# Layer norm ahead of the gates, second half of the batch: variance on all partitions by one product, Newton step on whole rows

## The chip, the cores and the metric

One Trainium2 chip, the kernel on all 8 of its cores. Each core computes 4 of the 32 batches by itself; no core waits for another. The metric is the device time of the slowest core in microseconds (us).

## The reference

Input x is (32, 375, 128). Three stages, each with its residual sum:

```python
h = tok(x)                                  # depthwise exponential filter of 128 taps: 375 -> 248 positions
h = h + attn(_layernorm(h))                 # gated long convolution by DFTs, 384 channels
h = h + ffn(_layernorm(h))                  # 8 experts, top 2, 128 -> 512 -> 128

def _layernorm(x, axis=-1, eps=1e-05):
    m = jnp.mean(x, axis=axis, keepdims=True)
    v = jnp.var(x, axis=axis, keepdims=True)
    return (x - m) / jnp.sqrt(v + eps)

def ffn(x):
    gates = softmax(x @ Wg + bg)
    topv, topi = top_k(gates, 2); topv = topv / sum(topv)
    combine = sum(one_hot(topi) * topv)
    hidden = relu(x @ W1[e] + b1[e]);  eout = hidden @ W2[e] + b2[e]
    return sum over e of combine[e] * eout[e]
```

The change concerns the second `_layernorm`, the one ahead of ffn. What it feeds is the gate product and the up products of all experts.

## The kernel before

Everything is laid out with the 128 features on the partitions. A core's 4 batches are two halves, t = 0 and t = 1, of 2 batches each: 2 x 248 = 496 positions, the columns (TOK) of one PSUM bank. Products are made exact enough by parts: an operand is split into a high part (rounded to float32r) and a low part, and three float32r products stand for one float32 product. A few products (centring, variance, spreading) are plain float32 and appear as two records each.

The whole order is written out by hand, one instruction stream for each engine, with semaphores between them. Nothing is reordered: an instruction that waits holds all that stand behind it on its engine.

The second half of the run is the expert loop: for t in 0, 1 and for k in 0 to 31, one step is `up(t, k)` (three products, from the normalised tokens hl3 to one 128-row part of an expert's hidden layer, lines 803, 804, 807) and `down` of the step four earlier (three products, from hid_hi and hid_lo to the expert's output, lines 825, 826, 847). Beside each step:
- ScalarE: `hidden(j)` (L1095) reads the up product from PSUM with bias and relu into hid, then `hidden_hi(j - 1)` (L1101) copies it to hid_hi. hidden(j) waits until hid_lo(j - 3) is written, since there are three hid buffers. up(k) waits for hidden(k - 2), since there are two PSUM banks.
- VectorE: `hid_lo(j)` (L1474) is hid less hid_hi, both in SBUF. After every fourth step `scale(t, e)` (L1440) takes an expert's output out of PSUM, with b2 and the routing weight.
- GpSimd: `add(t, e)` (L487) adds that to h2; in t = 0, for the first four experts, it also splits the weights of a later expert (`split_w2`, w_hi L437 and w_lo L439).

The normalisation for t = 1 is laid between the steps of t = 0, as are the attention's last product and the gates. In order: prep_att(1) at k = 14, prep_xc(1) at k = 19 (a centring product with a 128x128 matrix, L690), prep_sq at ScalarE's k = 20 (its square sq2 and a copy xc2), prep_var(1) at k = 22, prep_rstd(1) on ScalarE at k = 23 and on VectorE at k = 22, prep_rb(1) at k = 26, prep_xn(1) on VectorE at k = 25, prep_hi(1) on ScalarE at k = 28, prep_lo(1) on VectorE at k = 27, prep_gate(1) at k = 30, then the routing (prep_top, prep_index, prep_comb, prep_turn). The same names with t = 0 stand ahead of the expert loop.

The variance goes through a narrow form: four products with one column each put it on 124 partitions x 4 (AT, which is bank 7), ScalarE takes Ln and Exp of 124x4 (L1040, L1042), VectorE does one Newton step there in four operations (L1334 to L1339), spreads the result over a diagonal (L1193), and a product with a matrix of ones (L702) brings it back to all partitions as a row of 496 in PSUM, where prep_xn (L1346) multiplies it with xc2.

Of the kernel before, what the change touches and what calls it, by code (L numbers as in the profile page):

```python
# [53 lines left out]
def build(nc, x, start, lagw, uv, uv_first, wo, rows, w1, w2, lag_dft, fwd_parts, inv_parts, out):  # L54
    comb_dram = nc.dram_tensor("comb_dram", [T, NE * GROUPS, HALF], F32).ap()

    with ExitStack() as ctx:
        def sem(name):
            return ctx.enter_context(nc.semaphore(name))
# [9 lines left out]
        start_sb = sb("start_sb", [P, C_END])  # L69
        wo_sb = sb("wo_sb", [P, MC, P])  # L70
        centre = sb("centre", [P, P])
        ident = sb("ident", [P, P])
        mean_pad = sb("mean_pad", [P, RMS_ROWS[0] + 1])
        mean_col = mean_pad[:, RMS_ROWS[0]:RMS_ROWS[0] + 1]
# [169 lines left out]
        xc2_mm, sq2_done, xc2_done, var2 = sem("xc2_mm"), sem("sq2_done"), sem("xc2_done"), sem("var2")  # L244
        rs2_log, rs2_exp, rs2_steps = sem("rs2_log"), sem("rs2_exp"), sem("rs2_steps")
        spread2, rb2 = sem("spread2"), sem("rb2")
        xn2_done, hi2, lo2 = sem("xn2_done"), sem("hi2"), sem("lo2")
        gate_mm, lg_high, lg_done, gap_done, gap_exp = (
            sem(n) for n in ("gate_mm", "lg_high", "lg_done", "gap_done", "gap_exp"))
# [105 lines left out]
        def _(pool):  # L355
# [45 lines left out]
            for rows_of in (slice(0, EVEN_ROWS), slice(EVEN_ROWS, HALF)):  # L401
# [14 lines left out]
            pool.wait_ge(gate_done, 1)  # L416
            pool.tensor_tensor(gate_hl[:, 1], start_sb[:, C_WG:C_WG + NE], gate_hl[:, 0].bitcast(F32), ALU.subtract
                               ).then_inc(gate_done, 1)

            def low_w1(p):  # L420

# [74 lines left out]
        def _(pe):  # L496
# [195 lines left out]
            def prep_var(t):  # L692
                pe.wait_ge(sq2_done, t + 1)
                pe.wait_ge(xc2_done, t + 1)
                for q in range(GROUPS):
                    mm = pe.matmul(AT[0:HALF, q:q + 1], sq2[:, HALF * q:HALF * q + HALF], mean_col,
                                   start=True, stop=True)
                mm.then_inc(var2, 1)

            def prep_rb(t):  # L700
                pe.wait_ge(spread2, t + 1)
                pe.matmul(AT[:, 0:TOK], ones[:], spread[t][0:HALF].rearrange("p g l -> p (g l)"),  # L702
                          start=True, stop=True).then_inc(rb2, 1)
# [146 lines left out]
            for t in range(T):  # L850
                for k in range(NE * FC):
                    if t == 0:
                        if k == 1:
                            prep_gate(0)
                        if 3 <= k < 3 + MC:
                            inverse(3, 1, k - 3)
                        if k == 14:
                            prep_att(1)
                        if k == 19:
                            prep_xc(1)  # L860
                        if k == 22:
                            prep_var(1)
                        if k == 26:
                            prep_rb(1)
                        if k == 30:
                            prep_gate(1)
                    elif k == 3:
                        prep_turn(1)
                    up(t, k)
                    if t == 0 and k == 4:  # L870
                        prep_turn(0)
                    j = NE * FC * t + k
                    if LAG <= j < MORE:
                        down((j - LAG) // (NE * FC), (j - LAG) % (NE * FC))
                    elif j > MORE:
                        down(t, k - LAG - 1)
# [4 lines left out]
        def _(act):  # L881
# [155 lines left out]
            def prep_rstd(t):  # L1037

                act.wait_ge(var2, t + 1)
                act.activation(rs_l[:], AT[0:HALF, 0:GROUPS], ACT.Ln, bias=eps_col[0:HALF]).then_inc(rs2_log, 1)  # L1040
                act.wait_ge(rs2_log, t + 1)
                act.activation(rs_y[:], rs_l[:], ACT.Exp, scale=-0.5).then_inc(rs2_exp, 1)  # L1042

            def prep_hi(t):
                act.wait_ge(xn2_done, t + 1)
                act.activation(hl3[t][:, 0], xn2[:], ACT.Copy).then_inc(hi2, 1)
# [56 lines left out]
            for t in range(T):  # L1103
                for k in range(NE * FC):
                    if t == 0:
                        if k == 2:
                            prep_exp(0)
                        if k == 20:
                            prep_sq(1)
                        if k == 23:  # L1110
                            prep_rstd(1)
                        if k == 28:
                            prep_hi(1)
                    elif k == 0:
                        prep_exp(1)

                    j = NE * FC * t + k
                    hidden(j)
                    if j > 0:
                        hidden_hi(j - 1)  # L1120
# [3 lines left out]
        def _(dve):  # L1124
# [218 lines left out]
            def prep_xn(t):  # L1343
                dve.wait_ge(rb2, t + 1)
                dve.wait_ge(xc2_done, t + 1)
                dve.tensor_tensor(xn2[:], AT[:, 0:TOK], xc2[:], ALU.mult).then_inc(xn2_done, 1)  # L1346

            def prep_lo(t):
                dve.wait_ge(hi2, t + 1)
                dve.tensor_tensor(hl3[t][:, 1], xn2[:], hl3[t][:, 0].bitcast(F32), ALU.subtract).then_inc(lo2, 1)  # L1350
# [92 lines left out]
            for t in range(T):  # L1443
                for k in range(NE * FC):
                    if t == 0:
                        if k == 0:
                            prep_top(0)
                            prep_index(0)
                        if k == 1:
                            prep_comb(0)  # L1450
                        if k == 2:
                            prep_turn(0)
                        if 9 <= k < 9 + MC:
                            gated(1, k - 9)
                        if k == 15:
                            prep_h2(1)
                        if k == 22:
                            prep_rstd(1)
                        if k == 25:
                            prep_xn(1)  # L1460
                        if k == 27:
                            prep_lo(1)
                        if k == 29:
                            prep_top(1)
                            prep_index(1)
                        if k == 31:
                            prep_comb(1)
                    elif k == 2:
                        prep_turn(1)
                    j = NE * FC * t + k  # L1470
                    dve.wait_ge(hid_h, j + 1)
                    if j >= NR:
                        dve.wait_ge(down_mm, j - NR + 1)
                    dve.tensor_tensor(hid_lo[k % NR][:], hid[j % NH][:], hid_hi[k % NR][:].bitcast(F32), ALU.subtract  # L1474
                                      ).then_inc(hid_l, 1)
                    if k == 7:
                        scale(t, 0)
                    elif k % FC == 3:
                        if k > 7 and j < STEPS - 1:
                            scale(t, k // FC - 1)  # L1480
                        elif t > 0 and k == 3:
                            scale(t - 1, NE - 1)
                    elif j == STEPS - 2:
                        scale(t, NE - 2)
# [88 lines left out]
```

## Time and profile before

| what | value |
|---|---|
| runs before, all | 168.96, 165.78, 168.99 us, median 168.96 |
| the profiled execution | 165.26 us |
| its span on the slowest core (core 7) | 163.5 us |
| spans of all cores | 162.8 to 163.5 us |
| TensorE matmul busy | 156.6 us, 96% of the span, 798 instructions |
| VectorE busy | 125.3 us, 77%, 255 |
| ScalarE busy | 128.6 us, 79%, 235 |
| GpSimd busy | 72.2 us, 44%, 82 |

Busy time is an average over stages. Starts and durations of neighbouring instructions overlap somewhat, since the engines are pipelined: the distance from one start to the next is what an instruction costs its engine. Times in the rows are us from the start of the span.

### The profile page before, as it was taken

How to read it: one execution, taken by the hardware profiler on the slowest of the kernel's cores; microseconds unless marked ns; L12 is line 12 of the kernel's file. 1: busy time of each engine (PE TensorE's matmuls, PEld its weight loads, DVE VectorE, ACT ScalarE, POOL GpSimd, SP SyncE). 2: the span in 40 equal slices, each digit the busy share in tenths (PEclk: the TensorE clock that was granted, in tenths of full speed). 3: DMA queues.
4: the chain of work that ended last, by engine and by line, in shares of the span. 5: the costliest groups of instructions: out<-in, count | busy, mean ns of one | idle time of the engine just before them, and what ended most of it. 6: DMA issues, size and time to landing. Idle time of an engine off the chain costs nothing.

```text
span 163.5 us, 2563 instructions; the slowest of 8 cores (162.8 to 163.5 us)
## 1 busy us (share of the span) xinstructions
PE 156.6 (96%) x798; PEld 129.7 (79%) x798; DVE 125.3 (77%) x255; ACT 128.6 (79%) x235; POOL 72.2 (44%) x82
## 2 busy tenths in 40 slices
PE   7899999999999999899999999999999999999990
PEld 7546798989996888688868788788888888888890
DVE  6996788997999994945973847988985767587673
ACT  3975789999997457868847798696888888999950
POOL 7961614518294953300765548323213431344241
PEclk9999999999999999999999999999999999999997
DMA  3896899980166688716600000000008900000001
GB/s 58 217 238 137 225 262 262 267 169 15 17 113 105 193 181 165 128 55 267 181 4 0 2 0 0 0 0 4 0 16 232 286 30 4 4 0 0 0 0 62
DMA packets 5667, 15.93 MB, mean 97 GB/s; under 512 B 1179, under 2 KB 2338, under 8 KB 5398
## 3 DMA queue, kind: packets, MB, share of 16 engines
q1 hardware_dynamic: 4434, 11.15, 23.4%
q0 software_dynamic: 1216, 4.62, 15.7%
q8 instruction: 6, 0.10, 0.2%
q14 instruction: 7, 0.06, 0.1%
q10 hardware_dynamic: 4, 0.00, 0.0%
HBM read 15.23 MB, written 0.54 MB: 96 GB/s over the span
## 4 chain that ended last, share of the span: by engine, by line
PE 81%; DVE 9%; issue 2%; ACT 2%; POOL 2%; DMA 1%; DVEq 0%
PE ps L826 9%; PE ps L825 9%; PE ps L803 8%; PE ps L807 8%; PE ps L804 8%; PE ps L847 8%; PE ps L685 3%; PE ps L499 3%; PE ps L500 3%; PE ps L501 3%; PE ps L671 3%; PE ps L672 2%; PE ps L673 2%; DVE ys L1300 2%; DVE sc L1178 1%
## 5 line engine op out<-in xcount | busy, mean ns | idle before, releaser
L1474 DVE TENSOR_TENSOR hid_lo<-hid,hid_hi 128x496 fp32r<-128x496 f32 x64 | 48.4, 758 | 23.9 <-ACT hid_hi L1101 23.5
L1095 ACT ACTIVATE hid<-ps,start_sb 128x496 f32<-128x496 f32 x64 | 43.2, 674 | 14.8 <-PE ps L807 12.8
L487 POOL TENSOR_TENSOR h<-h,scaled 128x496 f32<-128x496 f32 x15 | 25.4, 1695 | 58.3 <-DVE scaled L1440 58.3
L1101 ACT ACTIVATE hid_hi<-hid 128x496 fp32r<-128x496 f32 x64 | 39.1, 611 | 0.5
L803 PE MATMUL ps<-hl,w_hi 128*128 128x496 f32 x64 | 26.2, 410 | 0.0
L825 PE MATMUL ps<-hid_hi,w_hi 128*128 128x496 f32 (+1 forms) x68 | 25.5, 375 | 0.0
L826 PE MATMUL ps<-hid_hi,w_lo 128*128 128x496 f32 (+1 forms) x68 | 25.4, 374 | 0.0
L807 PE MATMUL ps<-hl,w_hi 128*128 128x496 f32 x64 | 25.0, 390 | 0.0
L804 PE MATMUL ps<-hl,w_lo 128*128 128x496 f32 x64 | 24.7, 387 | 0.0
L847 PE MATMUL ps<-hid_lo,w_hi 128*128 128x496 f32 x60 | 23.2, 386 | 0.0
L671 PE MATMUL ps<-inv_hl,y_hi 124*128 124x248 f32 x48 | 14.5, 302 | 0.6 <-POOL y_lo L453 0.6
L825 PEld LDWEIGHTS ps<-hid_hi,w_hi 128*128 128x128 f32 x68 | 12.8, 188 | 2.4
L826 PEld LDWEIGHTS ps<-hid_hi,w_lo 128*128 128x128 f32 x68 | 12.8, 188 | 2.3
L803 PEld LDWEIGHTS ps<-hl,w_hi 128*128 128x128 f32 x64 | 12.0, 188 | 2.8 <-issue 0.5
L807 PEld LDWEIGHTS ps<-hl,w_hi 128*128 128x128 f32 x64 | 12.0, 187 | 2.7 <-DVE hl L1350 0.4
L804 PEld LDWEIGHTS ps<-hl,w_lo 128*128 128x128 f32 x64 | 12.0, 188 | 2.6 <-issue 0.7
L672 PE MATMUL ps<-inv_hl,y_hi 124*128 124x248 f32 x48 | 13.3, 278 | 0.0
L673 PE MATMUL ps<-inv_hl,y_lo 124*128 124x248 f32 x48 | 13.3, 277 | 0.0
L847 PEld LDWEIGHTS ps<-hid_lo,w_hi 128*128 128x128 f32 x60 | 11.3, 188 | 2.2
L1440 DVE SCALAR_TENSOR_TENSOR scaled<-ps,start_sb,cb 128x496 f32<-128x496 f32 x15 | 10.9, 728 | 0.0
L671 PEld LDWEIGHTS ps<-inv_hl,y_hi 124*128 124x128 f32 x48 | 9.0, 188 | 1.9 <-POOL y_lo L453 1.3
L453 POOL TENSOR_TENSOR y_lo<-ys,y_hi 124x768 fp32r<-124x768 f32 x4 | 7.6, 1908 | 5.4 <-ACT y_hi L1028 4.3
(209 smaller groups left out, 316.7 us busy)
## 6 DMA issues: line engine op xcount, KB each, us to landing
cb<-comb_dram SPq DMA_DIRECT2D x8, 496.0 KB, 7.4
w_lo<-w POOLq DMA_DIRECT2D x6, 512.0 KB, 5.6
w_raw<-w SPq DMA_DIRECT2D x4, 512.0 KB, 7.3
w_raw<-w SPq DMA_DIRECT2D x2, 1024.0 KB, 5.3
inv_hl<-inv_parts POOLq DMA_DIRECT2D x1, 868.0 KB, 6.5
xt<-x_t SPq DMA_DIRECT2D x2, 375.0 KB, 5.4
lag_table<-lag_dft SPq DMA_DIRECT2D x1, 434.0 KB
fwd_hl<-fwd_parts POOLq DMA_DIRECT2D x1, 434.0 KB, 4.2
```

Of the source, the lines that this page charges most:

```text
L487: pool.tensor_tensor(h2[t][:], h2[t][:], scaled[e % 2][:], ALU.add).then_inc(added, 1)
L671: pe.matmul(o, yh, hi, start=m == 0, stop=False, skip_group_check=True)
L672: pe.matmul(o, yh, lo, start=False, stop=False, skip_group_check=True)
L803: pe.matmul(o, w1_hi[:, e, w], hl3[t][:, 0], start=True, stop=False)
L804: pe.matmul(o, w1_lo[:, e, w], hl3[t][:, 0], start=False, stop=False)
L807: pe.matmul(o, w1_hi[:, e, w], hl3[t][:, 1], start=False, stop=True).then_inc(up_mm, 1)
L825: pe.matmul(o, w_hi, a, start=f == 0, stop=False)
L826: pe.matmul(o, w_lo, a, start=False, stop=False)
L847: pe.matmul(DOWN[e % 2][:, 0:TOK], w_hi, hid_lo[k % NR][:], start=False, stop=f == FC - 1).then_inc(down_mm, 1)
L1095: act.activation(hid[j % NH][:], bank[k % 2][:, 0:TOK], ACT.Relu, bias=col(C_B1 + k)).then_inc(hid_r, 1)
L1101: act.activation(hid_hi[j % NR][:], hid[j % NH][:], ACT.Copy).then_inc(hid_h, 1)
L1474: dve.tensor_tensor(hid_lo[k % NR][:], hid[j % NH][:], hid_hi[k % NR][:].bitcast(F32), ALU.subtract).then_inc(hid_l, 1)
```

## The change

For t = 1 alone the narrow form gives way to whole rows. A 128x128 matrix of 1/128 (mean_mat, set by GpSimd ahead of its part of the attention) replaces the column of 1/128: one product `var_whole` puts the variance of every position on all 128 partitions. ScalarE takes Ln and Exp of 128x496 into y_sb, which is free by then. VectorE does the Newton step on 128x496 in three operations, placed at k = 22, 23 and 24, and the multiplication with xc2 (with the factor -0.5) at k = 25. The product prep_rb(1) and the spread for t = 1 go. The half t = 0 keeps its form.

```diff
+            pool.memset(mean_mat[:], 1.0 / D).then_inc(mean_set, 1)
...
+            def var_whole():
+                pe.wait_ge(mean_set, 1)
+                pe.wait_ge(sq2_done, 2)
+                pe.wait_ge(xc2_done, 2)
+                pe.matmul(AT[:, 0:TOK], mean_mat[:], sq2[:], start=True, stop=True).then_inc(var2_whole, 1)
...
                         if k == 22:
-                            prep_var(1)
-                        if k == 26:
-                            prep_rb(1)
+                            var_whole()
...
+            def rstd_whole():
+                act.wait_ge(var2_whole, 1)
+                act.activation(y_sb[:, 0], AT[:, 0:TOK], ACT.Ln, bias=eps_col[:]).then_inc(rs2_whole, 1)
+                act.wait_ge(rs2_whole, 1)
+                act.activation(y_sb[:, 1], y_sb[:, 0], ACT.Exp, scale=-0.5).then_inc(rs2_whole, 1)
...
                         if k == 23:
-                            prep_rstd(1)
+                            rstd_whole()
...
+            rs_whole, rs_step = y_sb[:, 1], y_sb[:, 2]
+            def newton_square():
+                dve.wait_ge(rs2_whole, 2)
+                dve.tensor_tensor(rs_step, rs_whole, rs_whole, ALU.mult).then_inc(newton, 1)
+            def newton_error():
+                dve.wait_ge(newton, 1)
+                dve.scalar_tensor_tensor(rs_step, AT[:, 0:TOK], LN_EPS, rs_step, ALU.add, ALU.mult).then_inc(newton, 1)
+            def newton_root():
+                dve.wait_ge(newton, 2)
+                dve.scalar_tensor_tensor(rs_whole, rs_step, -3.0, rs_whole, ALU.add, ALU.mult).then_inc(newton, 1)
+            def xn_whole():
+                dve.wait_ge(newton, 3)
+                dve.wait_ge(xc2_done, 2)
+                dve.scalar_tensor_tensor(xn2[:], rs_whole, -0.5, xc2[:], ALU.mult, ALU.mult).then_inc(xn2_done, 1)
...
                         if k == 22:
-                            prep_rstd(1)
+                            newton_square()
+                        if k == 23:
+                            newton_error()
+                        if k == 24:
+                            newton_root()
                         if k == 25:
-                            prep_xn(1)
+                            xn_whole()
```

## Rows read from the trace of the kernel before

**Rows 1.** Cores: span in us and mean granted TensorE clock.
```profile
core 4: 162.8 us, clock 1.000
...
core 7: 163.5 us, clock 0.995
```

**Rows 2.** The page's 40 slices: busy tenths of TensorE, and its granted clock.
```profile
PE   7899999999999999899999999999999999999990
...
PEclk9999999999999999999999999999999999999997
```

**Rows 3.** Windows: busy us and instructions of each engine, clock, DMA share, GB/s.
```profile
104.00:108.00 4.00, 4.00 (x18) 3.14 (x17) 3.70 (x7) 3.64 (x7) 1.80 (x1) 1.00 0.00 0
```

**Rows 4.** Timeline of TensorE, 92 to 111 us: start, us, engine, line, operation.
```profile
92.42 0.99 PE L690 MATMUL ps<-h,centre 128*128 128x496 f32 x2
...
93.47 0.39 PE L804 MATMUL ps<-hl,w_lo 128*128 128x496 f32 x1
...
97.27 0.92 PE L696 MATMUL ps<-mean_pad,sq 128*124 128x1 f32 x8
...
98.36 0.39 PE L804 MATMUL ps<-hl,w_lo 128*128 128x496 f32 x1
...
103.55 1.09 PE L702 MATMUL ps<-spread,ones 124*128 124x496 f32 x2
...
104.71 0.39 PE L804 MATMUL ps<-hl,w_lo 128*128 128x496 f32 x1
...
109.89 0.17 PE L714 MATMUL ps<-gate_hl,hl 128*124 128x16 f32 x1
...
110.99 0.39 PE L804 MATMUL ps<-hl,w_lo 128*128 128x496 f32 x1
```

**Rows 5.** Timeline of ScalarE, 99 to 108 us.
```profile
99.01 0.67 ACT L1095 ACTIVATE hid<-ps,start_sb 128x496 f32<-128x496 f32 x1 [0.62 <-PE ps L807]
...
100.09 0.25 ACT L1040 ACTIVATE rs_l<-ps,eps_col 124x4 f32<-124x4 f32 x1
100.38 0.20 ACT L1042 ACTIVATE rs_y<-rs_l 124x4 f32<-124x4 f32 x1
100.49 0.66 ACT L1095 ACTIVATE hid<-ps,start_sb 128x496 f32<-128x496 f32 x1
...
104.17 0.68 ACT L1095 ACTIVATE hid<-ps,start_sb 128x496 f32<-128x496 f32 x1 [1.27 <-DVE hid_lo L1474]
...
107.80 0.61 ACT L1046 ACTIVATE hl<-sq 128x496 fp32r<-128x496 f32 x1
```

**Rows 6.** Timeline of VectorE, 101 to 109 us.
```profile
101.63 1.15 DVE L1339 SCALAR_TENSOR_TENSOR rs_y<-rs_t,rs_y 124x4 f32<-124x4 f32 x1
...
104.57 0.73 DVE L1440 SCALAR_TENSOR_TENSOR scaled<-ps,start_sb,cb 128x496 f32<-128x496 f32 x1
105.38 0.68 DVE L1474 TENSOR_TENSOR hid_lo<-hid,hid_hi 128x496 fp32r<-128x496 f32 x1
105.97 0.67 DVE L1346 TENSOR_TENSOR sq<-ps,xc 128x496 f32<-128x496 f32 x1
106.57 1.15 DVE L1474 TENSOR_TENSOR hid_lo<-hid,hid_hi 128x496 fp32r<-128x496 f32 x1
...
108.53 0.67 DVE L1350 TENSOR_TENSOR hl<-sq,hl 128x496 fp32r<-128x496 f32 x1
```

**Rows 7.** Timeline of GpSimd: before the inverse tables, and 101 to 106 us.
```profile
24.44 1.08 POOL L459 DMA_DIRECT2D inv_hl<-inv_parts  x2 [3.19 <-PE ps L591]
...
101.46 1.29 POOL L439 TENSOR_TENSOR w_lo<-w_raw,w_hi 128x512 fp32r<-128x512 f32 x1
...
105.38 1.80 POOL L487 TENSOR_TENSOR h<-h,scaled 128x496 f32<-128x496 f32 x1 [2.63 <-DVE scaled L1440]
```

**Rows 8.** Timeline of VectorE in the first half, 58 to 61 us.
```profile
58.28 0.67 DVE L1193 TENSOR_TENSOR spread<-ident,rs_y 124x496 f32<-124x496 f32 x1
58.88 2.59 DVE L1300 TENSOR_TENSOR ys<-pr 124x768 f32<-124x768 f32 x1
```

**Rows 9.** Timeline of GpSimd in the first half, 58 to 61 us.
```profile
58.48 2.18 POOL L453 TENSOR_TENSOR y_lo<-yc,y_hi 124x768 fp32r<-124x768 f32 x1 [1.04 <-ACT y_hi L1028]
```

More of the change, by code:

```diff
@@ L71, in build @@
         centre = sb("centre", [P, P])
+        mean_mat = sb("mean_mat", [P, P])
         ident = sb("ident", [P, P])
@@ L246, in build @@
         spread2, rb2 = sem("spread2"), sem("rb2")
+        mean_set, var2_whole, rs2_whole, newton = sem("mean_set"), sem("var2_whole"), sem("rs2_whole"), sem("newton")
         xn2_done, hi2, lo2 = sem("xn2_done"), sem("hi2"), sem("lo2")
```

## The prediction

> **What bounds the kernel now.** I looked first at the cores: all eight lie within 0.7 us of each other at full clock, so one trace may stand for all [rows 1]. Then the page's slices: from the third slice to the last but one TensorE shows nine tenths or more at an undiminished clock, but for one slice with an eight [rows 2]. A busy TensorE is not proof that it sets the end, so I read the windows around the second normalisation, which fills the stretch from 92 to 111 us: in 104 to 108 us TensorE is busy for the whole 4.00 us, while VectorE has 3.70 and ScalarE 3.64 [rows 3]. The other two run close behind, and this stretch is the most crowded of the second half.
>
> The start times in TensorE's timeline give the rate [rows 4]. Between the second product of step 22 (98.36) and the spread product (103.55) lie four steps less one product. One step is six products, so a step is (103.55 - 98.36) x 24/23 / 4 = 1.354 us and a product 0.226 us. No gap is left: the stream is limited by issue and not by a wait. So any product taken from the stream shortens the run by its own length, as long as nobody makes TensorE wait.
>
> **The change, TensorE.** What goes and comes, each as the distance from its start to the following second product, less one product [rows 4]:
> - prep_var(1), eight small records: 98.36 - 0.226 - 97.27 = 0.86 us, gone.
> - prep_rb(1): 104.71 - 0.226 - 103.55 = 0.93 us, gone.
> - var_whole, one 128x128 product with 496 float32 columns. The trace has its twin, the centring product L690, same shape and type: 93.47 - 0.226 - 92.42 = 0.82 us, added in the place of prep_var.
>
> The sum is 0.86 + 0.93 - 0.82 = 0.97 us less work, all of it in the path that sets the end. With no new wait, step 22 begins at 97.27 + 0.82 = 98.09, and the gate products, eight steps later, at 98.09 + 8 x 1.354 = 108.92 instead of 109.89.
>
> **ScalarE.** rs_l and rs_y, four columns, take 0.25 and 0.20 [rows 5]. The new pair has 496. I price Ln as the bias-and-PSUM activation beside it (0.67) and Exp as the 128x496 copy from SBUF (0.61, L1046). That another function costs the same per column is my assumption; the lower bound is the present 0.25 and 0.20, the upper one adds a few tenths. Ln begins at 100.05, Exp 0.04 after its end as now, and ends at 100.05 + 0.67 + 0.04 + 0.61 = 101.37. hidden(23) is queued behind it: it starts at 101.27, not 100.49, and ends at 101.94. up(25) wants its result at 98.09 + 3 x 1.354 = 102.15. So the 0.8 us more on ScalarE is covered, but by only 0.2 us. ScalarE had 1.27 us of idleness at 104.17 [rows 5] to catch up in.
>
> **VectorE.** The old step is one block: between the end of rs_y on ScalarE (100.38 + 0.20) and the spread product at 103.55 lie four tiny operations and spread [rows 4, 5]. Much of that block is not work: rs_y at L1339, 124x4, took 1.15 us [rows 6]. It ended at 102.78, just as GpSimd's w_lo ended at 101.46 + 1.29 = 102.75 [rows 7]. The same is seen with hid_lo at 106.57, 1.15 instead of 0.68, ended 0.54 after GpSimd's add (105.38 + 1.80 = 107.18). But prep_xn at 105.97, which reads PSUM and one SBUF tile, ran in 0.67 in the middle of that add [rows 6, 7]. So an operation with two SBUF inputs waits for a reading GpSimd operation, and one that takes one input from PSUM does not.
>
> The Trainium skill, "SBUF — State Buffer", section "Who interferes with whom", says that a DVE instruction with two SBUF inputs contends with a GpSimd instruction that reads SBUF, and that issue order decides. By this rule the trace agrees; taken to the end it speaks against this change, because newton_square, newton_root and xn_whole all have two SBUF inputs, where prep_xn had one from PSUM.
>
> Now the new order, step by step. newton_square may start at 101.41, beside w_lo; whichever is first, the two go one after the other and w_lo or the square ends near 103.3. hid_lo(22) follows and ends near 103.85 (today hidden(25) starts behind it at 104.17 [rows 5], so no loss). newton_error reads PSUM: 0.73 as scaled (L1440), with the next start 0.64 later. hid_lo(23) begins at 104.41, scale(0,4) at 105.00, before 104.57. newton_root is next, 105.64 to 106.32. The add of expert 4 is issued 0.81 after the scale begins, as in rows 6 and 7: 105.81. In the trace it then shares its time with hid_lo from 105.38 to 106.06 and needs 1.12 us of its own after that. What is queued now is hid_lo(24) and xn_whole, both with two SBUF inputs.
>
> Who gets in first? In the first half spread (58.28, until 58.95) runs, GpSimd's y_lo was issued at 58.48, and ys was issued at 58.88 back to back: ys took 2.59 us and ended after y_lo's end at 60.66 [rows 8, 9]. GpSimd got in between. Two cases follow:
> - (a) The add goes ahead of hid_lo(24). It ends at about 107.6, hid_lo(24) at 108.15, xn_whole at 108.75. hidden(27) has to wait for hid_lo(24): 108.19. hidden_hi(26) and prep_hi(1) follow, 109.28 to 109.89, then prep_lo(1) until 110.6. Gate at 110.62: 0.73 later than before.
> - (b) hid_lo(24) comes first (until 106.91) and the add ahead of xn_whole. The add ends at 108.04, xn_whole at 108.58, prep_hi 109.23; prep_lo stands behind hid_lo(25) and hid_lo(26) and ends at 110.35. Gate at 110.37: 0.48 later.
>
> So the chain to the gate, which has 0.69 us to spare today (prep_lo ends at 108.53 + 0.67 = 109.20, gate at 109.89), loses this cover twice: the gate wants to come 0.97 earlier, and the two terms come 1.1 to 1.4 later. TensorE gains 0.97 and then stands still for 1.45 to 1.7 us in down(24), down(25) or at the gate. What queues behind: up(30), and on VectorE prep_top(1), which waits for the gate, and hid_lo(29) behind it; down(29) wants that four steps later, over 5 us, so it stays covered.
>
> **GpSimd and the rest.** The memset of mean_mat is a 128x128 write. No row here is its twin; even at the 1.29 us of the 128x512 w_lo with its two inputs it fits into the 3.19 us in which GpSimd stood idle ahead of the inv_hl load at 24.44 [rows 7]. I take nothing; with that cover gone it would be at most 1.3 us on that load. The routing, the loads and the end keep their distances from the gate.
>
> **Forecast and reference.** The profiled execution took 165.26 us with a span of 163.5. Net +0.48 to +0.73: 165.7 to 166.0; I take 165.9. The three runs shown are 165.78, 168.96 and 168.99, with the median at the upper pair, 3.7 above the profiled one. Nothing in the trace of this execution explains that distance, and a median of the changed kernel can fall on either level.
>
> **Rivals.**
> - The cover holds. Speaks for it: the new VectorE operations are spread over four steps, and contention may fall otherwise. Against: the rows of L1339 and L1300. With no blocking at all, xn_whole ends at 107.5, hidden(27) at 107.6, prep_hi at 108.6, prep_lo at 109.3, the gate at 109.3: net -0.6, 164.7. If the chain hides entirely it is -0.97, 164.3.
> - The lock in full issue order, case (a) with newton_square too behind w_lo, and Ln and Exp 0.3 dearer each: hidden(23) then misses up(25) by 0.4 and everything behind moves with it: about +1.3, 166.5. The Trainium skill's issue-order rule of the page and section above, taken alone, gives case (a), 166.0.
> - Slower by over 2%: TensorE, standing still for about 1.7 us, is granted the lower of its clock levels, 1.2 GHz, afterwards. A product would then cost 0.45; each microsecond spent so costs 0.5, and more than 6.6 us of it would be needed to lose 3.3. At 7 to 10 us: 169.4 to 170.9. Against it: the granted clock of all slices but the last is full, also in the first of them, in which TensorE is only seven tenths busy [rows 2].
> - The removed products cost nothing today, because they fill a gap in which TensorE would wait anyway, and the change moves nothing: 165.3. Against it: eight steps around them run at 1.354 us with no gap [rows 4]. Its time lies between the forecast's and the next one's, and its chance is in theirs.
>
> **How the numbers follow.** Forecast (a or b) 0.62; cover holds 0.24; costlier ScalarE and lock 0.10; slow clock 0.02; something not foreseen 0.02. All but the last two lie within 2%, which is 3.3 us and about what a measurement of this kernel can tell from no change: within 0.96, slower 0.03, faster 0.01. The low end is the full saving, 164.3. The upper end is the forecast on the upper level of the runs shown, 168.99 + 0.6 = 169.6. Measured against an execution like the profiled one, the range is 164.3 to 166.5.
>
> **What would show it.** One L690-like product of 0.82 us in var_whole's place and none between steps 25 and 26; Ln at 0.67 and Exp at 0.61; one of hid_lo or xn_whole of 1.1 us or more beside the add that follows scale(0,4); the gate's first record near 110.4 to 110.6, with a gap on TensorE ahead of it or at L847 shortly before. I am wrong if the gate begins near 109, if xn_whole runs 0.7 us in the middle of an add, if Ln or Exp needs a multiple of a copy, or if the granted clock falls after the gap.

## The result, and the profile after

| | before | after |
|---|---|---|
| median of 22 executions each | 166.04 us | 167.01 us |
| ratio, 95% interval | | 1.0055 (1.0032 to 1.0079) |
| profiled execution, its span | 165.26, 163.5 us | 166.75, 164.9 us |
| TensorE matmul busy, records | 156.6 us, 798 | 156.5 us, 790 |

The change made the kernel slower by 0.92 us (0.53 to 1.31), well inside 2%, but clear of noise. The three runs shown before the prediction (median 168.96) were a poor sample of a kernel whose median is 166.04; the ratio leaves out executions in which one die ran slower.

The slowest core of the profiled execution after is core 4. All its times below are 0.92 later than those of core 7 before already at the variance product (98.19 against 97.27), so I read distances from that product. Its start scatters by more than that between cores and executions, and it does not depend on the change: the eight cores before lie between 96.68 and 97.42, and those of a second profiled execution after between 96.87 and 97.84.

TensorE after, the rows that answer to [rows 4]: the variance product, the second product of step 22, the end of down(24), up(29), the gate and up(30).
```profile
98.19 0.99 PE L709 MATMUL ps<-sq,mean_mat 128*128 128x496 f32 x2
...
99.24 0.38 PE L815 MATMUL ps<-hl,w_lo 128*128 128x496 f32 x1
...
107.97 0.38 PE L837 MATMUL ps<-hid_hi,w_lo 128*128 128x496 f32 x1
108.78 0.49 PE L858 MATMUL ps<-hid_lo,w_hi 128*128 128x496 f32 x1 [0.43 <-DVE hid_lo L1513]
109.55 0.50 PE L814 MATMUL ps<-hl,w_hi 128*128 128x496 f32 x1 [0.27 <-ACT hid L1111]
...
111.44 0.24 PE L725 MATMUL ps<-gate_hl,hl 128*124 128x16 f32 x1 [0.29 <-DVE hl L1385]
...
112.61 0.39 PE L815 MATMUL ps<-hl,w_lo 128*128 128x496 f32 x1
```
Before there is no bracket (no idle) in this stretch. After there are three: two for the late hid_lo(24), one for the late prep_lo(1). From variance product to gate it was 12.62 us on core 7 and is 13.25; to the second product of up(30) it was 13.72 and is 14.42. The bracket counts only the idle time left after the modelled end of the product before; the start times hold the true loss: without waits up(30)'s product would stand at 13.72 - 0.97 = 12.75, so TensorE stood still for 1.67 us.

VectorE after, the same stretch (answers to [rows 6]): newton_square, hid_lo(22), newton_error, scale(0,4), newton_root, hid_lo(24), xn_whole, hid_lo(25) with (26), prep_lo.
```profile
102.31 0.67 DVE L1368 TENSOR_TENSOR y_sb<-y_sb 128x496 f32<-128x496 f32 x1 [0.48 <-ACT y_sb L1058]
103.38 1.30 DVE L1513 TENSOR_TENSOR hid_lo<-hid,hid_hi 128x496 fp32r<-128x496 f32 x1 [0.39 <-ACT hid_hi L1117]
104.60 0.66 DVE L1372 SCALAR_TENSOR_TENSOR y_sb<-ps,y_sb 128x496 f32<-128x496 f32 x1
...
105.76 0.72 DVE L1475 SCALAR_TENSOR_TENSOR scaled<-ps,start_sb,cb 128x496 f32<-128x496 f32 x1
106.41 0.66 DVE L1376 SCALAR_TENSOR_TENSOR y_sb<-y_sb 128x496 f32<-128x496 f32 x1
106.99 1.73 DVE L1513 TENSOR_TENSOR hid_lo<-hid,hid_hi 128x496 fp32r<-128x496 f32 x1
108.65 0.66 DVE L1381 SCALAR_TENSOR_TENSOR sq<-y_sb,xc 128x496 f32<-128x496 f32 x1
109.23 1.48 DVE L1513 TENSOR_TENSOR hid_lo<-hid,hid_hi 128x496 fp32r<-128x496 f32 x2
110.62 0.67 DVE L1385 TENSOR_TENSOR hl<-sq,hl 128x496 fp32r<-128x496 f32 x1
```
GpSimd after (answers to [rows 7]): the low part of a weight, and the add of expert 4.
```profile
102.38 1.76 POOL L443 TENSOR_TENSOR w_lo<-w_raw,w_hi 128x512 fp32r<-128x512 f32 x1
106.56 1.63 POOL L491 TENSOR_TENSOR h<-h,scaled 128x496 f32<-128x496 f32 x1 [2.42 <-DVE scaled L1475]
```
The add is issued at 106.56, between newton_root (106.41) and hid_lo(24) (106.99), and ends at 108.19. hid_lo(24) ends at 108.72, 0.53 behind it: 1.73 us for an operation of 0.66.

ScalarE after (answers to [rows 5]): Ln, Exp, hidden(23), hidden(27), prep_hi.
```profile
100.95 0.67 ACT L1056 ACTIVATE y_sb<-ps,eps_col 128x496 f32<-128x496 f32 x1
101.65 0.62 ACT L1058 ACTIVATE y_sb<-y_sb 128x496 f32<-128x496 f32 x1
102.18 0.66 ACT L1111 ACTIVATE hid<-ps,start_sb 128x496 f32<-128x496 f32 x1
...
108.82 0.67 ACT L1111 ACTIVATE hid<-ps,start_sb 128x496 f32<-128x496 f32 x1 [1.71 <-DVE hid_lo L1513]
...
109.90 0.61 ACT L1062 ACTIVATE hl<-sq 128x496 fp32r<-128x496 f32 x1
```
Ln and Exp of a whole row cost what a copy costs, and step 25 was not delayed by them. ScalarE then stood still for 1.71 us for hid_lo(24).

### The profile page after: what moved, and what is told of

The parts are those of the page before. It is cut to its first block, busy times and chain, and to the rows that moved or that the text cites. A ratio compares the mean times of both kernels' runs of the same rounds, so it can differ in the third digit from the quotient of the medians.

```text
span 164.9 us, 2546 instructions; the slowest of 8 cores (163.5 to 165.0 us)
## 1 busy us (share of the span) xinstructions
PE 156.5 (95%) x790; PEld 129.0 (78%) x790; DVE 126.9 (77%) x253; ACT 129.3 (78%) x235; POOL 72.2 (44%) x83
## 4 chain that ended last, share of the span: by engine, by line
PE 74%; DVE 11%; issue 5%; ACT 4%; DMA 3%; POOL 2%; DVEq 0%; SPq 0%; ACTq 0%
PE ps L837 8%; PE ps L836 8%; PE ps L814 7%; PE ps L818 7%; PE ps L815 7%; PE ps L858 7%; DMA xt<-x_t 3%; PE ps L689 3%; PE ps L503 3%; PE ps L504 3%; PE ps L505 3%; PE ps L675 3%; PE ps L676 2%; PE ps L677 2%; DVE hid_lo L1513 2%
## 5 line engine op out<-in xcount | busy, mean ns | idle before, releaser
L1513 DVE TENSOR_TENSOR hid_lo<-hid,hid_hi 128x496 fp32r<-128x496 f32 x64 | 51.1, 802 | 21.2 <-ACT hid_hi L1117 20.9
L491 POOL TENSOR_TENSOR h<-h,scaled 128x496 f32<-128x496 f32 x15 | 24.8, 1656 | 59.2 <-DVE scaled L1475 59.2
```

Source lines behind the costliest of these rows:

```text
L491: pool.tensor_tensor(h2[t][:], h2[t][:], scaled[e % 2][:], ALU.add).then_inc(added, 1)
```

## The experiments

The theory: the removed products are worth 0.97 us on TensorE; they are lost, and more, because whole-row operations with two SBUF inputs meet GpSimd's add at the port that both use, and prep_lo(1) and hid_lo(24) come too late for TensorE. The rivals: the chain is too long by its own work; the loss lies upstream; the clock.

All results together. "Gate" and "last product" are us behind the start of the variance product, the median of the eight cores of one profiled execution. The ratio is to the kernel before, on the same chip.

| kernel | gate | last product | ratio (95%) |
|---|---|---|---|
| before | 12.60 | 62.17 | |
| after, first profile | 13.24 | 62.91 | 1.0055 (1.0032 to 1.0079) |
| before with the memset | 12.56 | 62.13 | 1.0014 (0.9984 to 1.0044) |
| after, run again | 13.24 | 62.88 | 1.0039 (1.0015 to 1.0062) |
| add held | 12.19 | 61.85 | 0.9981 (0.9959 to 1.0003) |
| no Newton step | 11.73 | 61.39 | 0.9937 (0.9913 to 0.9961) |
| gate one step later | 14.38 | 62.74 | 1.0048 (1.0030 to 1.0065) |
| add held, gate later | 13.32 | 62.63 | 1.0034 (1.0012 to 1.0056) |
| root early, results in PSUM | 12.43 | 62.05 | 0.9993 (0.9976 to 1.0010) |
| root early, results in SBUF | 13.02 | 63.4 | 1.0105 (1.0075 to 1.0136) |
| add held, gate and routing later | 13.33 | 64.5 | 1.0200 (1.0152 to 1.0248) |
| PSUM, gate and routing later | 13.40 | 63.14 | 1.0067 (1.0028 to 1.0106) |
| root early in SBUF, gap filled | 13.12 | 62.78 | 1.0048 (1.0005 to 1.0092) |
| results in PSUM only | 12.89 | 62.55 | 1.0012 (0.9979 to 1.0045) |
| add held, prep_hi and prep_lo earlier | 11.75 | 61.4 | 1.0019 (0.9990 to 1.0048) |

**The memset alone.**
```diff
+            pool.memset(mean_mat[:], 1.0 / D).then_inc(mean_set, 1)
```


> The kernel before, with nothing added but the mean_mat tile and its memset on GpSimd. It asks whether the part of the slowdown that the stretch between the variance and gate products does not show (0.92 us in all against 0.7 there) comes from an earlier place: a shifted layout or a memset in GpSimd's queue. Lock theory: nothing, ratio to before 1.000 (0.998 to 1.002). Rival, an upstream cost: 0.2 to 0.3 us more, 1.0015.

1.0014 with an interval that holds 1, and the mean span of all compared core executions is 163.33 against 163.29 us. Gate and last product are where they were. Upstream nothing is lost.

**The changed kernel again.**

> The changed kernel itself, on the same chip as the other experiments. Ratio to before 1.0045 to 1.0055 (0.7 to 0.9 us more), with 13.24 us from the variance product to the first gate product, as in its first profile.

1.0039, gate at 13.24. Mean core span 164.05 against 163.29, 0.76 more: this agrees with the 0.74 by which the last product moved against the variance product (62.91 - 62.17).

**The add held.**
```diff
                 if e > 0:
                     pool.wait_ge(added, NE * t + e)
+                if t == 0 and e == EH:
+                    pool.wait_ge(lo2, 2)
```


> The changed kernel with one wait more: GpSimd's add of expert 4 in the first half is held until prep_lo(1) has been written. Lock theory: hid_lo(24) falls from 1.73 to 0.68 us, the two gaps of TensorE at down(24) and up(29) go, and the gate comes about 13.24 - 1.2 = 12.0 us behind the variance product; ratio to before 0.997 (0.5 us less), about 1.2 us less than the changed kernel. Rival, the chain is too long by its own work (three whole-row operations on VectorE and two on ScalarE): holding the add changes nothing, 1.005, because the sum of the works ahead of the gate is as it was.

VectorE in that run (core 1), newton_root, hid_lo(24), xn_whole:
```profile
105.97 0.66 DVE L1378 SCALAR_TENSOR_TENSOR y_sb<-y_sb 128x496 f32<-128x496 f32 x1
106.55 0.66 DVE L1515 TENSOR_TENSOR hid_lo<-hid,hid_hi 128x496 fp32r<-128x496 f32 x1
107.14 0.66 DVE L1383 SCALAR_TENSOR_TENSOR sq<-y_sb,xc 128x496 f32<-128x496 f32 x1
```
GpSimd, the held add:
```profile
109.95 1.24 POOL L493 TENSOR_TENSOR h<-h,scaled 128x496 f32<-128x496 f32 x1 [6.25 <-DVE hl L1387]
```
Not one instruction less, and yet hid_lo(24) fell from 1.73 to 0.66, both gaps at down(24) and up(29) went, and the gate came 1.05 us sooner. The rival "too long by its own work" would have changed nothing. One gap of 0.28 is left at the gate. The add itself took 1.24 us: that is its length when nothing holds the port. The 1.80 in [rows 7] therefore already held a wait of about 0.56 for VectorE, and the 1.63 in the changed kernel one of about 0.4 (estimates, by 1.80 - 1.24 and 1.63 - 1.24).

**No Newton step.**
```diff
                         if k == 22:
-                            newton_square()
-                        if k == 23:
-                            newton_error()
-                        if k == 24:
-                            newton_root()
...
-                dve.wait_ge(newton, 3)
+                dve.wait_ge(rs2_whole, 2)
                 dve.wait_ge(xc2_done, 2)
-                dve.scalar_tensor_tensor(xn2[:], rs_whole, -0.5, xc2[:], ALU.mult, ALU.mult).then_inc(xn2_done, 1)
+                dve.scalar_tensor_tensor(xn2[:], rs_whole, 1.0, xc2[:], ALU.mult, ALU.mult).then_inc(xn2_done, 1)
```


> The changed kernel without its Newton step: xn is Exp's result times xc2, which leaves out the correction of 1/sqrt. Three VectorE operations (2 us) go, and xn_whole may still meet the add. Both theories want the saved product to show now: gate about 11.6 to 11.7 us behind the variance product against 12.6 before, ratio to before 0.994 to 0.995 (0.8 to 1.0 us less). If TensorE's saving of 0.97 us were not real, it would be near 1.000.

0.9937, or 1.04 us less (0.65 to 1.44), gate at 11.73 with no gap. The saving of 0.97 us on TensorE is real; the three VectorE operations stand between it and the end. xn_whole met the add here too (1.74 us), without harm.

**The gate one step later, alone and with the add held.**
```diff
-                        if k == 30:
+                        if k == 31:
                             prep_gate(1)
...
-                        if k == 29:
+                        if k == 30:
                             prep_top(1)
```


> The changed kernel with the gate product one step later (k = 31, and VectorE's prep_top at k = 30). Of the 1.54 us of standstill in the changed kernel, 0.37 lies at the gate and 1.17 at down(24) and up(29). Lock theory: only the 0.37 go, the two gaps stay, ratio to before about 1.002. Rival, the chain to the gate by its length alone sets the loss: one step (1.35 us) more room gives back everything, ratio 0.994 to 0.995.

> The changed kernel with both: the add of expert 4 held until prep_lo(1), and the gate product one step later. Lock theory: no gap is left, and the whole 0.97 us of removed products shows: ratio to before 0.994 to 0.995. Rival: the held add or the later routing gives something back behind the gate (scale(0,5), the routing table of the second half), 0.997 to 1.000.

The first is 1.0048 against an expected 1.002, the gaps at down(24) and up(29) unchanged (0.41 and 0.28): more room at the gate does not help, so the chain to the gate is not the only debtor. Of the 0.37 expected back, the last product shows 0.17. The second is a miss: 1.0034 instead of 0.995. The wait had moved. ScalarE in that run (core 0), at the start of the second half:
```profile
115.98 0.21 ACT L1068 ACTIVATE ed<-gap 124x4 f32<-124x4 f32 x1 [1.90 <-DVE gap L1405]
```
prep_exp(1) waited 1.90 us for the routing, hidden(32) stood behind it, and TensorE was idle for 0.84 us there (1.1 by its start times). prep_exp had kept its place while its producer moved. Another 0.3 us had gone before: the gate stands at 13.32, and without waits it would stand at 12.62 - 0.97 + 1.354 = 13.00.

**The port by itself: results in PSUM, and newton_root's place.** Three kernels. In two of them the results of newton_error and newton_root go to PSUM; in two newton_root stands before scale(0,4).
```diff
-                dve.scalar_tensor_tensor(rs_step, AT[:, 0:TOK], LN_EPS, rs_step, ALU.add, ALU.mult).then_inc(newton, 1)
+                dve.scalar_tensor_tensor(AT[:, 0:TOK], AT[:, 0:TOK], LN_EPS, rs_step, ALU.add, ALU.mult).then_inc(newton, 1)
...
-                dve.scalar_tensor_tensor(rs_whole, rs_step, -3.0, rs_whole, ALU.add, ALU.mult).then_inc(newton, 1)
+                dve.scalar_tensor_tensor(AT[:, 0:TOK], AT[:, 0:TOK], -3.0, rs_whole, ALU.add, ALU.mult).then_inc(newton, 1)
...
-                dve.scalar_tensor_tensor(xn2[:], rs_whole, -0.5, xc2[:], ALU.mult, ALU.mult).then_inc(xn2_done, 1)
+                dve.scalar_tensor_tensor(xn2[:], AT[:, 0:TOK], -0.5, xc2[:], ALU.mult, ALU.mult).then_inc(xn2_done, 1)
```
```diff
-                        if k == 24:
-                            newton_root()
...
+                    if t == 0 and k == 23:
+                        newton_root()
```


> The changed kernel with the results of newton_error and newton_root in PSUM (the bank of the variance), so that newton_root and xn_whole have one SBUF input each, and with newton_root in front of scale(0,4) instead of behind it. The works are as before, no wait is added, the add of expert 4 is where it was. Lock theory: xn_whole takes 0.67 in the middle of the add, only hid_lo(25) behind it is blocked (1.15 to 1.2), the gate comes about 12.45 us behind the variance product, ratio to before 0.999 to 1.000. Rival, the chain's own work: as the changed kernel, 13.2 us and 1.005.

> As the run with the results in PSUM, but with them in SBUF as in the changed kernel: newton_root alone is moved in front of scale(0,4). Lock theory: hid_lo(24) now starts ahead of the add as in the kernel before (0.67), and xn_whole with its two SBUF inputs is the blocked one, 1.7 to 1.8 us: the gate comes 12.9 to 13.1 us behind the variance product, ratio to before 1.002 to 1.003. The distance to the run with PSUM, 0.5 us, is then the price of xn_whole's second SBUF input alone. Rival: the place of newton_root decides and not the port, then both runs are alike.

> The changed kernel with the results of newton_error and newton_root in PSUM, with newton_root left behind scale(0,4). Lock theory: newton_root and xn_whole run unblocked now, but hid_lo(24) between them is issued behind the add and is the one that waits (1.7 us), and xn_whole stands behind it in VectorE's queue: the gate comes 13.1 to 13.3 us behind the variance product, ratio to before 1.004 to 1.005, as the changed kernel. Rival, xn_whole's second SBUF input by itself is the price: the gate comes at 12.4 and the ratio is 0.999 to 1.000.

VectorE with newton_root early and PSUM (core 5): hid_lo(24), xn_whole, hid_lo(25) with (26).
```profile
106.36 0.66 DVE L1511 TENSOR_TENSOR hid_lo<-hid,hid_hi 128x496 fp32r<-128x496 f32 x1
106.94 0.66 DVE L1381 SCALAR_TENSOR_TENSOR sq<-ps,xc 128x496 f32<-128x496 f32 x1
107.52 1.74 DVE L1511 TENSOR_TENSOR hid_lo<-hid,hid_hi 128x496 fp32r<-128x496 f32 x2
```
Its add:
```profile
106.51 1.62 POOL L491 TENSOR_TENSOR h<-h,scaled 128x496 f32<-128x496 f32 x1 [3.00 <-DVE scaled L1475]
```
VectorE with newton_root early and SBUF (core 1): hid_lo(24), xn_whole.
```profile
106.07 0.66 DVE L1511 TENSOR_TENSOR hid_lo<-hid,hid_hi 128x496 fp32r<-128x496 f32 x1
106.65 1.73 DVE L1381 SCALAR_TENSOR_TENSOR sq<-y_sb,xc 128x496 f32<-128x496 f32 x1
```
Its add:
```profile
106.22 1.62 POOL L491 TENSOR_TENSOR h<-h,scaled 128x496 f32<-128x496 f32 x1 [3.01 <-DVE scaled L1475]
```
This pair is the cleanest. The same operation at the same place in the same add takes 0.66 with one input in PSUM and 1.73 with both in SBUF, and the gate moves from 12.43 to 13.02, as expected (12.45 and 12.9 to 13.1). The edit moves the results of newton_error and newton_root too, but up to there the two kernels run alike: hid_lo(24) starts 8.81 us behind the variance product with PSUM (106.36 - 97.55) and 8.82 with SBUF (106.07 - 97.25), and takes 0.66 in both. The time of the second, 1.0105, was not as expected; that is the next point.

The third kernel (results in PSUM, newton_root behind scale) fell between both theories: gate at 12.89, 1.0012. Its rows (core 7), newton_root, hid_lo(24), xn_whole:
```profile
105.70 0.67 DVE L1376 SCALAR_TENSOR_TENSOR ps<-ps,y_sb 128x496 f32<-128x496 f32 x1
106.28 1.37 DVE L1513 TENSOR_TENSOR hid_lo<-hid,hid_hi 128x496 fp32r<-128x496 f32 x1
107.58 0.66 DVE L1381 SCALAR_TENSOR_TENSOR sq<-ps,xc 128x496 f32<-128x496 f32 x1
```
Its add:
```profile
105.86 1.26 POOL L491 TENSOR_TENSOR h<-h,scaled 128x496 f32<-128x496 f32 x1 [2.42 <-DVE scaled L1475]
```
hid_lo(24) is the blocked one, as expected, but for 1.37 instead of 1.73. newton_root no longer holds the port when the add is issued, so the add takes 1.26 and not 1.63 us and is out of the way sooner. I had not counted this way back, from VectorE to GpSimd.

**The clock.** In the kernel with newton_root early in SBUF, TensorE reaches the gate 13.02 - 11.65 = 1.37 us late, and most of that is one standstill. TensorE of core 0, the last product of down(25) and the gate:
```profile
109.04 0.49 PE L858 MATMUL ps<-hid_lo,w_hi 128*128 128x496 f32 x1
110.30 0.24 PE L725 MATMUL ps<-gate_hl,hl 128*124 128x16 f32 x1 [0.77 <-DVE hl L1385]
```
The starts lie 1.26 apart, 1.03 more than a product's 0.226. In its 6 compared executions 20 of 48 core records show a mean granted clock under 0.993, the slowest core's each time; with the kernel before on that chip it was 2 of 232 records. Windows of core 0: TensorE busy, then the other engines, then the granted clock.
```profile
109.00:110.00 1.00, 0.49 (x1) 0.19 (x1) 1.00 (x2) 0.97 (x3) 0.00 (x0) 1.00 0.00 0
110.00:111.00 1.00, 0.70 (x7) 0.73 (x7) 0.86 (x3) 1.00 (x3) 0.00 (x0) 1.00 0.00 0
...
112.00:113.00 1.00, 1.00 (x5) 0.80 (x4) 0.90 (x8) 0.88 (x2) 1.00 (x1) 0.56 0.00 0
113.00:114.00 1.00, 1.00 (x4) 0.83 (x3) 1.00 (x10) 0.30 (x1) 0.30 (x1) 0.50 0.07 16
114.00:115.00 1.00, 1.00 (x3) 0.78 (x3) 0.26 (x1) 0.56 (x1) 0.00 (x0) 0.50 0.00 0
115.00:116.00 1.00, 1.00 (x5) 0.81 (x4) 0.35 (x1) 0.71 (x3) 0.00 (x0) 0.73 0.00 0
```
The clock falls to 0.50, the 1.2 GHz level, between 112 and 113 us, some 2 us behind the end of the standstill (110.30), and comes back in 115 to 116 us. What is missing from a full clock in these four windows, 0.44 + 0.50 + 0.50 + 0.27 = 1.71 us, is near the delay of the last product on such cores, 1.5 us (64.2 against 62.7). Core 1, with the same standstill, kept its clock:
```profile
113.00:114.00 1.00, 1.00 (x6) 0.82 (x5) 1.00 (x10) 0.82 (x2) 0.29 (x1) 1.00 0.09 16
```
To test whether the standstill brings this, five useless 128x128 products were put in front of the gate:
```diff
                         if k == 30:
+                            keep_busy(5, 5, centre)
                             prep_gate(1)
```


> The kernel with newton_root in front of scale(0,4) and its result in SBUF, with five 128x128 products without use put in front of the gate product, so that TensorE works through about 1.05 of the 1.37 us in which it waits there. The wait itself stays. In the run without them 20 of 48 core records showed a lower granted clock, the slowest core's in all 6 runs (0.50 for some 3 us behind the gate, 1.5 us lost). Theory that the standstill costs the clock: no core is lowered, gate still 13.0 us behind the variance product, ratio to before 1.002 to 1.003. Rival, the lowered clock has nothing to do with the standstill: again about 1.010.

The lowered records fell from 20 of 48 to 1 of 96 (before on that chip: 5 of 224). The gate was at 13.12. The ratio, 1.0048 (1.0005 to 1.0092), is above the expected one, though 1.003 lies inside its interval; mean core span 0.65 more. Its two longest executions (168.24 and 168.34 us) had their slowest core at a full clock, so they have another cause. The kernel with the standstill and the one with it filled ran on different chips, and the first was not run on the second's chip. That the standstill costs the clock is therefore likely and not shown; a run below speaks against its length alone being the cause.

**Can the whole 0.97 us be had with the Newton step?** Two attempts with the gate one step later (the edit above) and the routing behind it later too. The edit shows TensorE's prep_turn, ScalarE's prep_exp, and VectorE's prep_comb and prep_turn. The first attempt holds the add as well; the second has the results in PSUM and newton_root early:
```diff
-                    elif k == 3:
+                    elif k == 4:
                         prep_turn(1)
...
-                    elif k == 0:
+                    elif k == 1:
                         prep_exp(1)
...
-                        if k == 31:
+                    elif k == 1:
                             prep_comb(1)
-                    elif k == 2:
+                    elif k == 3:
                         prep_turn(1)
```


> The changed kernel with the add of expert 4 held until prep_lo(1), the gate product one step later, and this time what follows the gate one step later too: prep_exp(1) and prep_comb(1) at k = 1 of the second half, prep_turn(1) one step later on both engines. In the run without the last part ScalarE stood in prep_exp for 1.90 us, hidden(32) behind it, and TensorE lost 0.8 us in the first step of the second half. Theory: with that gone no gap is left, ratio to before 0.994 to 0.995 (0.97 us less). Rival: the held add pushes the next add and hid_lo(29) behind it, and something of the 0.8 stays: 0.997 to 0.999.

> The kernel with the Newton results in PSUM and newton_root in front of scale(0,4), with no held add, and with the gate and the routing one step later. prep_lo(1) was ready 12.4 us behind the variance product and the gate is now wanted at 13.0, so its gap (0.8 us in all) should go: ratio to before 0.994 to 0.995. Rival: the blocked hid_lo operations move a wait to the gate's successors, 0.997 or more.

Both failed: 1.020 and 1.0067. TensorE in the first (core 3) waits for the routing in prep_turn(1), the transpose of the routing table:
```profile
120.09 0.28 PE L733 MATMUL ps<-ident,comb 124*32 124x124 f32 x1 [2.00 <-DVE comb L1428]
```
prep_comb(1), two steps later on VectorE, came in the queue behind adds and scales, and TensorE was idle for 2.00 us at the transpose. The clock fell here too (25 of 48 records). The same place in the second attempt (core 3):
```profile
120.59 0.28 PE L731 MATMUL ps<-ident,comb 124*32 124x124 f32 x1 [1.33 <-DVE comb L1426]
```
The gate was free in both attempts: no idle time stands before it in any core. It began at 13.33 and 13.40 instead of 13.00, because the first products of the two steps before it had started up to 0.2 us late; where the trace names a cause, it is ScalarE's hidden.

The second attempt matters for the clock. Its standstill of 1.33 us (0.77 by the same measure in the kernel with newton_root early in SBUF) stood on all eight cores, on the chip of the filled kernel, and only 2 of its 96 core records show a clock under 0.993. On the same chip the first attempt, idle for 2.00 us, showed 25 of 48. So a standstill longer than the one at the gate need not lower the clock. What else it takes stays open: the chip, the place in the run and what TensorE does around the standstill all differ.

The last attempt leaves the gate and changes only the order behind xn_whole, with the add held:
```diff
-                        if k == 28:
-                            prep_hi(1)
...
                     hidden(j)
+                    if j == 27:
+                        prep_hi(1)
...
-                        if k == 27:
+                        if k == 26:
                             prep_lo(1)
```


> The changed kernel with the add of expert 4 held until prep_lo(1), and the last two steps of the chain taken from behind their neighbours: prep_hi(1) right behind hidden(27) and ahead of hidden_hi(26) on ScalarE, prep_lo(1) ahead of hid_lo(26) on VectorE; the gate stays at k = 30. With the held add alone prep_lo ended 12.04 us behind the variance product and the gate began at 12.19. Theory: the rest of the loss, 0.54 us, is queue order; prep_lo ends at 11.4, the gate begins at 11.65 to 11.75 without a gap, ratio to before 0.994 to 0.995 (0.9 to 1.0 us less, all of the removed products). Rival, the rest is the chain's own length or comes back as a wait for hid_lo(26), hid_lo(27) or the next add: 0.997 to 0.999.

The trace did as expected: gate at 11.75, no gap, on four of the eight cores the last product at 61.3 (0.85 less than before). The time did not: 1.0019 (0.9990 to 1.0048). VectorE of the slowest core (core 7), scale(1,0):
```profile
129.18 0.73 DVE L1477 SCALAR_TENSOR_TENSOR scaled<-ps,start_sb,cb 128x496 f32<-128x496 f32 x1 [1.87 <-DMA cb<-comb_dram]
```
On that core the routing table's load for the second half landed late, and the last product came at 61.95, 0.65 behind the good cores. TensorE is earlier now, while the table's source, cT, is not: its copy stands in VectorE's queue behind two hid_lo that met an add (2.34 us). So the load has 0.7 us less room: 6.55 us from cT's store to scale(1,0) on core 1 (119.88 to 126.43), against 7.22 before (119.92 to 127.14). That is only part of it: on core 7 the way from the store to scale(1,0) took 8.5 us (120.7 to 129.18), more than the room of before as well. Mean core span fell by 0.51 us (163.60 to 163.09), but the slowest core sets the time. In 5 of the 11 compared executions the slowest core's clock was low as well, in none of the 14 of before on that chip. Why it fell there, with no gap of TensorE at the gate, stays open.

## Why the prediction was right or wrong

**The stated time was wrong where the sum met the runs.** "The profiled execution took 165.26 us ... Net +0.48 to +0.73: 165.7 to 166.0; I take 165.9" adds the net to one execution, and compares it with a median. The step that failed is this one: the distance from the profiled execution to the kernel's median was put at nothing. Over 22 executions it was 166.04 - 165.26 = 0.78 us, more than the whole net of 0.48 to 0.73. So 165.9 lies below the measured median before (166.04), and further below the 168.96 of the three runs shown (1.8% faster), while my own sum said 0.36% slower and slower by 0.55% was measured. I wrote that a median could fall on either level and covered both with the range (167.01 lies in it), but a point that mixes a sum on one level with a reference on the other forecasts the wrong sign. The net should have been carried to the median: 166.04 + 0.48 to 0.73 gives 166.5 to 166.8, against 167.01.

**The saving** of 0.97: right. var_whole costs 99.24 - 0.226 - 98.19 = 0.82, and the kernel without Newton step gained 1.04 (0.65 to 1.44).

**ScalarE**: right. Ln 0.67, Exp 0.62, hidden(23) 3.99 behind the variance product (4.00 forecast), no delay of step 25.

**The port and its order**, case (a): right in order, a little long in its steps. The gate lost 13.25 - 12.62 = 0.63 us of distance, forecast 0.73.

| us behind the variance product | forecast (a) | measured |
|---|---|---|
| newton_square starts | 4.14 | 4.12 |
| hid_lo(22) ends | 6.58 | 6.49 |
| newton_root starts | 8.37 | 8.22 |
| hid_lo(24) ends | 10.88 | 10.53 |
| xn_whole ends | 11.48 | 11.12 |
| gate | 13.35 | 13.25 |

A term that was mis-sized here is the add: I took 1.80 from [rows 7] as its length. It was 1.63, and 1.24 when nothing is in its way. That shortens the chain by 0.2 to 0.35; the rest of the way to the gate ran in ScalarE's and VectorE's queues and took most of it back.

**The net**: +0.74 by the last product (62.91 - 62.17), at the upper end of the forecast +0.48 to +0.73, and 0.76 by mean core span on a second chip. The 0.92 of the first comparison differs from it by less than its uncertainty. In 5 of its 21 compared executions the slowest core's granted clock was 0.985 or 0.986, with times of 167.39 to 168.37, and the median of the other 16 is 166.78. That is not shown to come from the change: on the next chip the changed kernel had none (0 of 88 core records under 0.993), and on a third chip the kernel before had 5 such executions of 28.

**The rival "slow clock"** I gave 0.02 and a price of over 3.3 us, because the first slice of [rows 2] had shown a full clock at seven tenths busy. In the changed kernel itself no such loss is shown. In the variant with newton_root early in SBUF it came in a smaller form: some 3 us at the lower level and 1.5 us lost, in 20 of 48 core records. One slice with an average was too little to argue from that it can't happen.

**The rule on issue order.** Of two operations on the port the earlier one went through and the later one waited: root, add, hid_lo(24) in the changed kernel, and hid_lo(24), add, xn_whole with newton_root early. The Trainium skill, "SBUF — State Buffer", section "Who interferes with whom", says that the shared port pair is an exclusive lock and that issue order decides who blocks; with this the traces agree: the add is issued at 106.56 and ends at 108.19, and hid_lo(24), issued at 106.99, ends 0.53 us behind it.

**What was shown and what not.** Shown: the second SBUF input of xn_whole (0.6 us at the gate), the add as the blocker (held, 1.05 us), and the removed products (0.97). Not shown: that the standstill lowers the clock (filled, it went away, but on another chip, and a longer one elsewhere did not lower it), the lower clock in the last experiment, and a version with the Newton step that is faster beyond doubt. The one with the add held is best of these, 0.9981 (0.9959 to 1.0003). Leaving the step out gave 0.9937, at the cost of its correction.

## What to carry to other kernels

When a product is saved on a saturated engine, compute the slack of the chain that feeds it at its new, earlier time; here 0.69 us of slack stood against 0.97 us of saving and 1.1 us of later work. Where VectorE and GpSimd run side by side, count for each VectorE operation how many inputs lie in SBUF and what GpSimd has been issued just before; keeping one input of xn_whole in PSUM was worth 0.6 us at the gate, with no work removed. And look at the granted clock behind a standstill before you price it by its length: in one kernel here the clock cost another 1.5 us on the cores where it fell, and in another, with a longer standstill, nothing.

## What the runs showed of the hardware that I had not expected

- A 128x496 float32 operation of VectorE takes the same 0.66 to 0.67 us whether it writes SBUF or PSUM (L1372 in both kernels), while its hold on the port shows up in GpSimd's add: 1.24 to 1.26 us with no hold, 1.62 to 1.80 with one at its issue.
- Ln and Exp over 496 columns take 0.67 and 0.62 us, the same as a biased Relu and a copy of that shape.
- The granted clock fell to 0.50 for about 3 us some 2 us behind a standstill (windows of 1 us with TensorE at 0.49 and 0.70 busy), on some cores and not on others with the same timeline. Filled with useless products, on another chip, 1 of 96 records was low; a longer standstill there, in another kernel, left it full in all but 2 of 96.
